# Layers with a smaller value window on TensorE, probabilities turned on VectorE, and the inverse roots on GpSimd

**Profiler page.** One profiled execution on the slowest core, in us unless ns is written; L12 is line 12 of the kernel. 1 busy time (PEld: TensorE's weight loads), 2 busy tenths in 40 slices (PEclk: granted clock), 3 DMA queues, 4 the chain that ended last, 5 costly groups with the idle time before them and its releaser, 6 DMA issues. The chain is left out here.

```text
span 4242.4 us, 100433 instructions
## 1 busy us (share of the span) xinstructions
PE 3844.9 (91%) x39104; PEld 3131.6 (74%) x39488; DVE 3137.8 (74%) x7181; ACT 2717.4 (64%) x4894; POOL 2073.3 (49%) x1217
## 2 busy tenths in 40 slices
PE   3778778999999999999999999999999999999997
PEld 2555546877787877778787777778787787778774
DVE  5655538877777878777787777787777777878772
ACT  0344446767677676767677676767767676776763
POOL 1000016655565655555565555655555555656550
PEclk7888889999999999999999999999999999999998
DMA  3222210000000000000000000000000000000000
GB/s 109 74 69 80 58 35 11 2 2 2 12 2 2 16 2 2 12 2 17 2 2 7 7 2 16 2 2 12 2 16 2 2 7 7 2 7 2 2 2 20
DMA packets 70627, 66.46 MB, mean 16 GB/s; under 512 B 5374, under 2 KB 65020, under 8 KB 70140
## 3 DMA queue, kind: packets, MB, share of 16 engines
q1 hardware_dynamic: 70156, 60.00, 5.1%
HBM read 38.76 MB, written 21.23 MB: 14 GB/s over the span
## 5 line engine op out<-in xcount | busy, mean ns | idle before, releaser
L1261 POOL TENSOR_TENSOR rot_a<-rot_a,rot_b 128x1024 f32<-128x1024 f32 x384 | 907.9, 2364 | 347.7 <-DVE rot_b L1082 347.4
L1278 POOL TENSOR_TENSOR probs<-probs,rden 128x512 f32<-128x512 f32 x384 | 401.1, 1044 | 1146.2 <-DVE rden L1150 1146.2
L1082 DVE TENSOR_TENSOR rot_a<-psum,rotary_table 128x512 f32<-128x512 f32 x768 | 525.7, 685 | 411.3 <-ACT sq L933 409.9
L703 PE MATMUL psum<-wqk,xs 128*128 128x256 f32 x3072 | 746.3, 386 | 83.7 <-ACT xs L917 61.8
L788 PEld LDWEIGHTS psum<-z_t,m_of 128*128 128x128 f32 x6144 | 734.4, 192 | 116.0 <-issue 114.4
L970 ACT COPY z_t<-psum 128x512 f32<-128x512 f32 x768 | 412.4, 589 | 624.7 <-PE psum L770 624.7
L788 PE MATMUL psum<-z_t,m_of 128*128 128x128 f32 x6144 | 749.6, 275 | 0.0
L703 PEld LDWEIGHTS psum<-wqk,xs 128*128 128x128 f32 x3072 | 570.0, 192 | 225.6 <-issue 87.8
L1270 POOL TENSOR_TENSOR rot_a<-rot_a,rnorm 128x1024 f32<-128x1024 f32 x384 | 731.5, 1905 | 0.0
L933 ACT ACTIVATE sq<-psum 128x512 f32<-128x512 f32 x768 | 449.9, 602 | 279.4 <-PE psum L703 279.0
L719 PE MATMUL psum<-ident,rot_a 128*128 128x128 f32 x3072 | 484.7, 280 | 47.1 <-ACT windows L955 46.4
(11 more groups left out here) (130 smaller groups left out, 5883.4 us busy)
## 6 DMA issues: line engine op xcount, KB each, us to landing
att_scratch<-att_parts SPq DMA_DIRECT2D x48, 384.0 KB, 3.3
att_stacked<-att_scratch SPq DMA_DIRECT2D x32, 576.0 KB
wqk<-w_qkv SPq DMA_DIRECT2D x24, 256.0 KB, 3.3
wvt<-w_vt SPq DMA_DIRECT2D x6, 512.0 KB, 4.8
wo<-w_o SPq DMA_DIRECT2D x6, 512.0 KB, 5.9
out<-x_rows SPq DMA_DIRECT2D x8, 256.0 KB, 3.4
w<-w SPq DMA_DIRECT2D x6, 341.0 KB
w<-w SPq DMA_DIRECT2D x12, 64.0 KB
```

The source lines that it names most:

```text
L703: last = pe.matmul(psum[:, RAW_A + half, i * 2 * P:(i + 1) * 2 * P], xs[:, u.n % 2, PAD + t * P:PAD + (t + 1) * P], wqk[:, u.pair].rearran ...
L1082: last = dve.tensor_tensor(dst.rearrange("p (a h d) -> p a h d", a=4, h=2), raw_v, tab.unsqueeze(2).broadcast_to([P, 4, 2, DH]), ALU.mult)
L1261: pool.tensor_tensor(a, a, b[:, :, ::-1, :], ALU.add).then_inc(rotated, 1)
L1278: pool.tensor_tensor(p, p, rden[:, u.two, :].unsqueeze(2).broadcast_to([P, 8, GK]), ALU.mult) \
```

**Starting point.**

| | before |
|---|---|
| time, median of 3 runs (lowest, highest) | 4243.76 us (4228.45, 4245.14) |
| profiled execution: time, span | 4244.28 us, 4242.4 us |
| TensorE busy (weight loads apart) | 3844.9 us, 91% (3131.6 us, 74%) |
| VectorE busy | 3137.8 us, 74% |
| ScalarE busy | 2717.4 us, 64% |
| GpSimd busy | 2073.3 us, 49% |

**Reference program.**

```python
def attn_layer(x, Wqkv, qs, ksc, Wo):       # 16 heads of 64
    q, k, v = split_heads(x @ Wqkv)
    q, k = l2norm(q) * qs, l2norm(k) * ksc
    q = q * cos * scale + rotate_half(q) * sin * scale
    k = k * cos * inv + rotate_half(k) * sin * inv
    # windows of 32 queries see their own 32 keys and the 32 before
    out = softmax(mask(8 * q @ k.T)) @ v
    return out @ Wo

def ffn_layer(x, g, b, W1, b1, W2, b2):
    a, gate = split((layernorm(x) * g + b) @ W1 + b1)
    return a * gelu(gate) @ W2 + b2

for i in range(6):
    x = attn_layer(shift_tokens(x), ...) + x
    x = ffn_layer(shift_tokens(x), ...) + x
```

**Modification.** The window of values is cut into the 32 rows before and the own 32 rows, each a product over 32 rows that accumulates in PSUM, so `x` is turned once for a unit. Scores are made for each head from 64 rows of q and k and lie in two banks. The turned q and k, the rows, the scores and the weighed values share banks 2 to 5. VectorE turns the probabilities in 32x32 blocks, and ScalarE's copies of them, of the windows and of k in two halves are replaced. GpSimd takes all steps of the inverse roots (12 for norms, 11 for variances, with other polynomials than before). VectorE writes the rotation's second product with swapped halves, and GpSimd adds it straight. The slots begin with the scores. The core of the diff:

```diff
-    TURN_LAG, SCORE_LAG, WEIGH_LAG, P_LAG, COPY_LAG, VALUE_LAG, OUT_LAG = 4, 5, 6, 7, 8, 11, 12
-    KEYS_LAG, ADD_LAG, NORM_LAG, SCALE_LAG = 3, 1, 2, 3
+    TURN_LAG, SCORE_LAG, WEIGH_LAG, VALUE_LAG, OUT_LAG = 4, 5, 6, 10, 11
+    KEYS_LAG, ADD_LAG, NORM_LAG, SCALE_LAG = 5, 1, 2, 3
     FFN_START = PAIRS + OUT_LAG
     TOTAL, BATCHES = DEPTH * UNITS, DEPTH * B
     SLOTS = TOTAL + OUT_LAG + 12
     GROUP = 4
-    PAD = GK + W
+    PAD = W
     M_BATCH = 4
-    STEPS = NEWTON + 1
+    STEPS, VAR_STEPS = 12, 11
...
-        RAW_A, RAW_B, TURN, SCORE, Z_A, Z_B, OUT, FFN = range(8)
+        RAW_A, RAW_B, OUT, FFN = 0, 1, 6, 7
+        SHARED = 2
+        Q_BANK, K_BANK, SCORE = SHARED, SHARED + 1, SHARED + 2
...
-                if half == 0 and u.g % 2 and u.g >= 3:
-                    pe.wait_ge(norm_step, STEPS * ((u.g - 1) // 2))
...
-                    pe.wait_ge(windows_ready, u.g + 1)
-                else:
-                    pe.wait_ge(q_ready, u.g + 1)
+                    need(pe, z_ready, 2 * (u.g + TURN_LAG - VALUE_LAG))
+                    need(pe, rows_ready, u.g + TURN_LAG - KEYS_LAG)
+                    if u.g < VALUE_LAG:
+                        need(pe, k_ready, u.g)
                 src = rot_a[:, u.a_buf].rearrange("p (t a d) -> p t a d", t=NT, a=2)
                 for t in range(NT):
-                    last = pe.transpose(psum[:, TURN, t * P:(t + 1) * P], src[:, t, j, :], ident[:])
+                    last = pe.transpose(psum[:, (Q_BANK, K_BANK)[j], t * P:(t + 1) * P], src[:, t, j, :], ident[:])
                 last.then_inc((q_turned, k_turned)[j], 1)
...
+            def take_shared(s):
+
+                if s - TURN_LAG < 0 or s - VALUE_LAG >= TOTAL:
+                    return
+                if s - TURN_LAG < TOTAL:
+                    pe.wait_ge(k_ready, s - TURN_LAG + 1)
+                else:
+                    pe.wait_ge(z_ready, 2 * (s - VALUE_LAG))
+                    pe.wait_ge(rows_ready, min(s - KEYS_LAG, TOTAL))
+
+            def turn_rows(u):
+
+                if u is None:
+                    return
+                t, own = u.pair // 2, u.pair % 2
+                first = PAD + t * P - (0 if own else W)
+                pe.transpose(psum[:, SHARED, N // 2:N // 2 + P], xs[:, u.n % 2, first:first + P], ident[:]) \
+                    .then_inc(rows_turned, 1)
...
-                need(pe, p_ready, u.g - 2)
-                pe.matmul(psum[:, SCORE, :], identb[:], mask[:], start=True, stop=True)
+                need(pe, z_ready, 2 * (u.g + SCORE_LAG - VALUE_LAG) - 1)
+                if u.g < VALUE_LAG:
+                    need(pe, centred, u.g)
+                for h in range(2):
+                    pe.matmul(psum[:, SCORE + h, :NT * GK], identb[:], mask[:], start=True, stop=True)
                 for t in range(NT):
                     for w in range(4):
-                        q0 = t * P + w * W
-                        last = pe.matmul(psum[W * w:W * w + W, SCORE, t * P:(t + 1) * P],
-                                         q_t[:, u.two, q0:q0 + W], k_t[:, u.two, :, q0:q0 + GK],
-                                         start=False, stop=True, skip_group_check=True)
...
+            def values(u, s):
+
+                if u is None:
+                    return
+                pe.wait_ge(p_turned, GROUP * (u.group + 1))
+                if s - SCORE_LAG < TOTAL:
+                    pe.wait_ge(centred, s - SCORE_LAG + 1)
+                for own in range(2):
+                    for w in range(4):
+                        rows = slice(W * w, W * w + W)
+                        last = pe.matmul(psum[:, SHARED + w, 0:N // 2], rows_of[rows, u.n % 2, u.member, own, :],
+                                         probs_t[rows, u.group % 2, 2 * u.member + own].rearrange("p a h q -> p (a h q)"),
+                                         start=own == 0, stop=own == 1)
...
             for s in range(SLOTS):
+                scores(unit_at(s, SCORE_LAG))
+                turn(unit_at(s, TURN_LAG), 0)
+                turn(unit_at(s, TURN_LAG), 1)
                 project(unit_at(s, 0), 0)
                 project(unit_at(s, 0), 1)
-                turn(unit_at(s, TURN_LAG), 0)
-                scores(unit_at(s, SCORE_LAG))
-                values(unit_at(s, VALUE_LAG))
-                turn(unit_at(s, TURN_LAG), 1)
                 ffn_first(s)
+                take_shared(s)
+                turn_rows(unit_at(s, KEYS_LAG))
+                values(unit_at(s, VALUE_LAG), s)
                 project_out(unit_at(s, OUT_LAG))
-                turn_windows(unit_at(s, KEYS_LAG))
-                turn_probs(unit_at(s, P_LAG))
                 ffn_second(s)
...
-            def copy_q(u):
-                if u is None:
-                    return
-                act.wait_ge(q_turned, u.g + 1)
-                need(act, scored, u.g - 1)
-                act.copy(q_t[:, u.two, :], psum[:, TURN, :]).then_inc(q_ready, 1)
-
-            def copy_k(u):
-                if u is None:
-                    return
-                act.wait_ge(k_turned, u.g + 1)
-                act.copy(k_t[0:DH, u.two, 0, W:], psum[0:DH, TURN, :])
-                act.copy(k_t[DH:P, u.two, 1, W:], psum[DH:P, TURN, :]).then_inc(k_ready, 1)
-
-            def copy_windows(u):
-                if u is None:
-                    return
-                act.wait_ge(windows_turned, u.g + 1)
-                need(act, zed, PAIRS * (u.n - 2) + GROUP + min((u.pair + 1) // 2, 3) + 1)
-                first, count, keys = window_part(u)
-                act.copy(windows[:keys, u.n % 2, first:first + count, :],
-                         psum[:keys, TURN, 0:count * C].rearrange("p (w c) -> p w c", c=C)).then_inc(windows_ready, 1)
+            def copy_turned(u, j):
+                if u is None:
+                    return
+                act.wait_ge((q_turned, k_turned)[j], u.g + 1)
+                if j == 0:
+                    need(act, scored, u.g - 1)
+                    act.copy(q_t[:, u.two, :], psum[:, Q_BANK, :]).then_inc(q_ready, 1)
+                else:
+                    act.copy(k_t[:, u.two, W:], psum[:, K_BANK, :]).then_inc(k_ready, 1)
+
+            def copy_rows(u):
+                if u is None:
+                    return
+                act.wait_ge(rows_turned, u.g + 1)
+                need(act, zed, PAIRS * (u.n - 2) + GROUP + u.pair // 2 + 1)
+                act.copy(rows_of[:, u.n % 2, u.pair // 2, u.pair % 2, :], psum[:, SHARED, N // 2:N // 2 + P]) \
+                    .then_inc(rows_ready, 1)
...
+                for i in (2, 0):
+                    act.copy(z_t[:, u.two, :, i * W:(i + 2) * W].rearrange("p a (w q) -> p w a q", w=2),
+                                    psum[:, SHARED + i:SHARED + i + 2, 0:N // 2].rearrange("p w (a q) -> p w a q", q=W)) \
+                        .then_inc(z_ready, 1)
...
-                copy_probs_t(unit_at(s, COPY_LAG))
                 copy_gate(batch_at(s, 7), 1)
                 copy_m(m_piece_at(s - 1, 5, 1), 1)
                 copy_m(m_piece_at(s - 1, 7, 2), 2)
+                copy_turned(unit_at(s, TURN_LAG), 0)
+                copy_turned(unit_at(s, TURN_LAG), 1)
+                exps(unit_at(s, SCORE_LAG))
...
-                for i in range(2):
-                    dst = (rot_a[:, u.a_buf], rot_b[:, u.two])[i][:, half * N:(half + 1) * N]
-                    tab = table[:, u.layer % 2, i, half * (N // 2):(half + 1) * (N // 2)].rearrange("p (a d) -> p a d", d=DH)
-                    last = dve.tensor_tensor(dst.rearrange("p (a h d) -> p a h d", a=4, h=2), raw_v,
-                                             tab.unsqueeze(2).broadcast_to([P, 4, 2, DH]), ALU.mult)
+                tab = [table[:, u.layer % 2, i, half * (N // 2):(half + 1) * (N // 2)].rearrange("p (a d) -> p a d", d=DH)
+                       .unsqueeze(2).broadcast_to([P, 4, 2, DH]) for i in range(2)]
+                dst = [x[:, half * N:(half + 1) * N].rearrange("p (a h d) -> p a h d", a=4, h=2)
+                       for x in (rot_a[:, u.a_buf], rot_b[:, u.two])]
+                dve.tensor_tensor(dst[0], raw_v, tab[0], ALU.mult)
+                turned = [x.rearrange("p a h (s d) -> p a h s d", s=2) for x in (dst[1], raw_v, tab[1])]
+                last = dve.tensor_tensor(turned[0][:, :, :, ::-1, :], turned[1], turned[2], ALU.mult)
...
+            def turn_probs(u):
+
+                if u is None:
+                    return
+                dve.wait_ge(weighed, u.g + 1)
+                if u.member == 0:
+                    need(dve, zed, GROUP * (u.group - 1))
+                dve.transpose(probs_t[:, u.group % 2, :, u.member].rearrange("p b h q -> p h b q"),
+                              probs[:, u.four, :].rearrange("p (h b q) -> p h b q", h=2, q=W)).then_inc(p_turned, 1)
...
-                add_attention(batch_at(s, 0))
-                subtract_mean(batch_at(s, 2))
-                copy_variance(batch_at(s, 3))
```

(116 more changed lines are left out.)

110 lines of the change are left out of this document (29 added, 81 removed).

**Effect.** Change in run time: -5.8%.

| | before | after |
|---|---|---|
| time, median of 4 runs each | 4239.39 us | 3987.66 us (3984.03 to 4001.07) |
| ratio, 95% interval | | 0.9415 (0.9384 to 0.9445) |
| profiled span | 4242.4 us | 3984.9 us |

The change took 252 us off. (With one run more, the median of the kernel before is 4239.39 us here, not 4243.76.) Busy over the whole span, GpSimd went from 2073.3 to 2738.7 us busy, ScalarE from 2717.4 to 2198.3, VectorE from 3137.8 to 2997.2, TensorE from 3844.9 to 3655.2. The 384 sums of squares, one for each unit, ran from 621.2 to 4118.9 us of the trace before and run from 619.0 to 3873.0 us after: the layers' slots hold 244 of the 252 us.

A forecast was written before the change was run, and what follows sets the result against it. TensorE's own work was taken to bound the layers' slots: -0.6 + 0.65 - 0.25 = -0.2 us a slot, times 384 is -77 us, with -9 us of drain 4158, rounded to 4150 us; range 3920 to 4300 us.

The forecast's parts named there:

- The direction and the bound: Layer slots: TensorE's own work bounds them, busy 572 of 600 us; -0.2 us a slot; faster 0.64.
- What leaves TensorE: TensorE's turns of the probabilities and more than half of the window turns go: 0.6 us a slot less.
- The term that failed: Scores on TensorE: 64 records of 64 columns for 32 of 128; about 0.65 us a slot given back.
- loads set the pace: Scores on TensorE: if loads or issue set the pace, at 25 ns a load, 64 records take 1.6 to 1.8 us.
- fewer columns streamed in all: Scores on TensorE: the 64 records over half the rows stream fewer columns in all, but the loads double.
- Half of the waits going: TensorE's waits, 0.43 us a slot: half go, as projections or output products lie over copies and centring; -0.25 us in the sum.
- GpSimd at 7 us a slot: GpSimd's 5.3 us a slot become about 7 with six small steps on top, below the slot.
- the straight sum on GpSimd: GpSimd's rotation: falls from 2.36 us towards twice 1.04 us.
- Small steps on GpSimd: Six small steps a slot added on GpSimd, estimated at 0.3 us each.
- the line through 1044 and 1905 ns: GpSimd's step times of 1044 ns at 512 and 1905 ns at 1024 elements, used to estimate 0.3 us a small step.

The follow-up runs named there:

- the heads apart: The changed kernel with the same 64 score records, all of the first head before all of the second: 4000.11 us, ratio 0.9416.

**Why the prediction was wrong in size.**

A slot is the time in which one of the 384 units (one layer, batch and pair of heads) enters the pipeline; a turn is a transpose. "Work" is the part of a slot in which TensorE does not wait for another engine.

- **The direction and the bound were right.** The forecast was 4150 us from TensorE's own work, 0.2 us less a slot; the time is 3987.66, and the slot of the layers went from 9.23 to 8.60 us. TensorE's work for one slot fell from 8.92 to 8.34 us, and 0.58 x 384 = 223 us of the measured 252.
- **What leaves TensorE was sized about right.** The forecast took 0.6 us a slot for the turns of the probabilities and of the windows. From start to start in one slot it was 0.43 and 0.08 us, 0.51.
- **The term that failed is the scores.** The step was: 35.8 us of busy time over 1408 loads make 25 ns each, so loads set the pace, so twice the records take 1.6 to 1.8 us and give back 0.65 us. They take 0.79 us where they took 1.01, so 0.22 us is gained, and the term is 0.87 us off, more than the whole measured change of the slot (0.63). The 25 ns were no price of a load: with twice the loads and half the columns in each matmul they are 11 ns. Nor are fewer columns streamed in all, as the forecast had it: 32 records of 128 and 64 of 64 are 4096 both. With the scores alone put back over full rows, in the changed kernel, they took 1.02 us again, and the kernel 25 us more, not less. With the same 64 records sorted so that neighbours lie on the same rows they took 0.92 us, still less than the 32, and the time stayed. So more of the 0.22 us comes from neighbours on different rows (0.13) than from the smaller records alone (0.09), and neither shows a loss by the number of loads.
- **Half of the waits going was wrong.** The forecast took 0.25 us a slot for it. They went from 0.31 to 0.27 us. Those for two ScalarE copies vanished (31.6 of 2400 us behind the GELU, 43.4 us in a slot without one), and as long ones came for GpSimd's scaling, in 38 of 279 slots, up to 2.1 us. The forecast had GpSimd at 7 us a slot and took that as room; it is 1979.7 us busy of 2400, 7.1 us a slot, but the eleven variance steps, which the forecast did not count, fall into one slot of eight and take 3.1 us there. That the mean was met is luck in part: the straight sum on GpSimd brought nothing (2366 ns for 2364, where about 2.1 us were forecast).
- **The errors partly cancelled.** With the scores at the measured 0.79 us and the other terms as forecast, the sum would be -0.6 - 0.22 - 0.25 = -1.07 us a slot, and the time some 3824 us. The measured terms are -0.51 (turns), -0.22 (scores), -0.03 (weighed values), -0.04 (waits) and +0.08 (output product), and about +0.08 us that a lower clock of TensorE costs behind some of the waits for GpSimd. That makes -0.64, where the slots say -0.63.

**The main cause of the 6%**: TensorE sets the slot, and the change takes 0.58 us off its work, the turns of the probabilities (0.43) and part of the scores (0.22) above all; VectorE, which makes the transposes now, gave its roots to GpSimd for it. Put back one at a time in the changed kernel, four turns on TensorE cost 73 us (turns of q made twice, in place of those of the probabilities), the scores over full rows 25 us, and the inverse roots on VectorE, by the Newton steps of the kernel before, 127 us (4123.53 us). The prices need not add up to the 252 us.

TensorE's work alone pays about half of its length. With three of the four turns taken out of the kernel before and nothing else, TensorE's work fell by 0.25 us a slot and its waits for ScalarE rose by 0.11, and the time fell by 53 us of the 96 that the work is worth over 384 slots. Whether the other half comes back with lighter engines around it is shown for VectorE alone, and in one placement of the roots: with them there the kernel is 2.9% faster than before, without them 5.9%. VectorE is then busy 7.9 us in a slot of 8.92, so it is not full. TensorE waits for the roots 120.5 us of 2400, because they lie in the bank of its next projection and end late in VectorE's list. How much of the 127 us is the load of VectorE and how much that placement is not shown. For ScalarE, 421.6 to 361.2 us busy of 600, the relief is seen in the traces (75 us of 2400 in waits for its copies before, none after), and no run isolates it.

**A rival that fell**: that the place of the GELU in ScalarE's list made the waits before. With the GELU moved behind the copies of windows and shifted state in the kernel before, the time was 0.5% longer, the wait for the windows gone and one of 50.6 us of 2400 for the turned probabilities in its place; and the gain of taking three turns away stayed at 50 us. The larger wait, for the shifted state, stayed at 43.4 us, so the place of the GELU has nothing to do with it.

**What stays open**: why the output product is 0.08 us a slot dearer; how the gain splits between the new order of the slot, ScalarE's lost copies and the shared banks, which no run took apart; and what the roots on GpSimd would have done in the kernel before, alone, or on VectorE of the changed kernel spread out and in a bank of their own.

**What to carry to other kernels.**

The busy time of a group divided by its records is no price of a record: here it was 25 ns a load beside matmuls of 128 columns and 11 ns beside those of 64. Before such a figure is multiplied by a new count, ask what else could set it. Work taken off the fullest engine pays fully only where the other engines have room at each point of the slot, so ask what comes in bursts (here eleven small steps once in eight slots), not what the mean busy share is. A step moved between VectorE and GpSimd is to be priced by where its operands lie. A wait for a copy is to be traced to what stands ahead of that copy in the slot of the wait, before a cause is named for it.

**What the hardware showed beside.**

- **Some waits cost more than their length on TensorE.** In the kernel after, behind a wait of 2.00 us for GpSimd, eight turns took 1.97 us and a projection 2.66, where others took 1.09 and 1.89. The granted clock of that stretch is 0.50, that is 1.2 of 2.4 GHz, after TensorE had stood idle; behind another wait of 2.00 us the turns took 1.09 and the clock is 1.00. The timeline, then windows (length, busy of PE, PEld, DVE, ACT, POOL, clock, DMA):

```profile
2226.87 1.09 PE L714 MATMUL psum<-ident,rot_a 128*128 128x128 f32 x8 [2.00 <-POOL rot_a L1201]
...
2499.05 1.97 PE L714 MATMUL psum<-ident,rot_a 128*128 128x128 f32 x8 [2.00 <-POOL rot_a L1201]
2500.81 2.66 PE L697 MATMUL psum<-wqk,xs 128*128 128x256 f32 x8
```

```profile
2226.90:2228.50 1.60, 1.60 (x12) 1.52 (x13) 0.65 (x2) 0.94 (x2) 1.60 (x2) 1.00 0.00 0
...
2500.80:2502.00 1.20, 1.20 (x5) 1.02 (x4) 1.04 (x1) 0.92 (x2) 1.20 (x1) 0.50 0.00 0
```

  The slow one cost 0.88 + 0.77 = 1.65 us beside its 2.00. Of the 35 waits of 2.0 us between 1000 and 3400 us, 14 are followed by slow turns and 21 are not; what tells them apart the rows do not show. 14 x 1.65 is 23 us, about 0.08 us a slot. The table's "work" holds this. Such slow turns follow 3 of the 39 waits with the heads apart (longest wait 1.8 us), and none with the scores over full rows (longest 1.6) or with q turned twice (1.2). So the 0.06 to 0.37 us that the work grew in these runs is up to 0.08 less than what was added to TensorE.
- **Small steps on GpSimd** of 32 elements take 218 to 295 ns, and start some 300 to 390 ns after one another (2504.26, 2504.64, 2504.94 us in the trace after), so that a step costs the 0.3 us and more that was estimated for one (the line through 1044 and 1905 ns gives 0.24).
- **A VectorE step with operands in SBUF can stand until GpSimd's instruction ends**: 1.84 us for 0.17, and a mean of 696 ns for one whose median is 191. With one operand, the iterate, in PSUM, such a product took 182 ns on average in 402 steps, and none took over 189.
